# VectorE's order in attention: low halves of transposed groups, and one reciprocal, ahead of the row maximum

## The edit

VectorE's instructions stay the same in number and size; some change places. In steps 1, 2 and 7 of each unit the low half of the step's first group (four blocks, 128x512) is made ahead of the row maximum, and in step 2 also ahead of the rotation's sum. The odd steps' reciprocal is issued ahead of the place of the rotation's sum, which no odd step has, so nothing moves by it. The reciprocal of tile 7 (1024 keys), which stood at the end of the next unit's step 0, now stands ahead of that step's maximum.

```diff
--- before.py
+++ after.py
@@ -91,6 +91,8 @@
 
 T_LAG = 2
 ROPE_LAG = 2
+
+LOW_FIRST_AT = [1, 2, 7]
 
 PAIR_SPLITS_AT = {"o": 13, "v": 25, "k": 21, "q": 23}
 DRAIN_STEPS = 8
@@ -1386,6 +1388,15 @@
                     dve.wait_ge(exp_done, STEPS * q + s + 1)
                     dve.reciprocal(inv_sum[:, s % 4:s % 4 + 1], row_sum[:, s % 4:s % 4 + 1]).then_inc(inv_done, 1)
 
+            def turned_low(q, s, n):
+                i = s % SEQ_TILES
+                count = tile_groups(i)[n][1]
+                dve.wait_ge(pT_high, groups_before(q, s) + n + 1)
+                bank = T_BANK + (GROUPS_AT[i] + n) % 2
+                low(dve, turned_place(i, n, False),
+                    ps[:, bank, 0:P * count].rearrange("p (a b) -> p a b", a=count),
+                    turned_place(i, n, True)).then_inc(pT_ready, 1)
+
             def stats_pair(j):
 
                 c = j // 2
@@ -1439,10 +1450,15 @@
                         dve.wait_ge(y_done, index + 1)
                         need(dve, y_added, index - 3)
                         dve.tensor_tensor(tiles, ps[:, y_bank(p, t - 1, last), :], tiles, ALU.add).then_inc(y_added, 1)
+                    groups = list(copies_of_step(p, t, first))
+                    if t % 2 == 1:
+                        invert_sum(p, t, first)
+                    if t < STEPS and t % SEQ_TILES in LOW_FIRST_AT and groups:
+                        turned_low(*groups.pop(0))
                     turn = rotation_to_end(p, t, first, last)
                     if turn:
                         rope_sum(turn[2], turn[3])
-                    if t % 2 == 1:
+                    if t % SEQ_TILES == 0:
                         invert_sum(p, t, first)
                     if t < STEPS:
 
@@ -1460,14 +1476,8 @@
                         rope_low_part(dve, 2 + t, 0, 2 + t)
                     if first and t == 0:
                         layer_norm_low(2 * CHUNKS - 1, CHUNKS - 1)
-                    for q, s, n in copies_of_step(p, t, first):
-                        i = s % SEQ_TILES
-                        count = tile_groups(i)[n][1]
-                        dve.wait_ge(pT_high, groups_before(q, s) + n + 1)
-                        bank = T_BANK + (GROUPS_AT[i] + n) % 2
-                        low(dve, turned_place(i, n, False),
-                            ps[:, bank, 0:P * count].rearrange("p (a b) -> p a b", a=count),
-                            turned_place(i, n, True)).then_inc(pT_ready, 1)
+                    for group in groups:
+                        turned_low(*group)
                     side = side_work(p, t, first, last)
                     if side and side[0] == "proj":
                         rope_cos(side[2], side[3], misc_bank(t))
@@ -1478,7 +1488,7 @@
                         _, u, c, index = o
                         dve.wait_ge(o_high, index + 1)
                         low(dve, o_place(u, c, False), ps[:, PV_BANK, :], o_place(u, c, True)).then_inc(o_ready, 1)
-                    if t % 2 == 0:
+                    if t % 2 == 0 and t % SEQ_TILES != 0:
                         invert_sum(p, t, first)
                     for kind, at in PAIR_SPLITS_AT.items():
                         if t == at + 1 and (kind == "o" or not last):
```

## The computation

```python
q, k, v = x @ wq, x @ wk, x @ wv                    # 16 heads of 128
q, k = llama_rope(q), llama_rope(k)
logits = einsum('bqnh,bknh->bnqk', q / sqrt(128), k)
logits = where(causal, logits, -1e30)
probs = softmax(logits, axis=-1)
attn = einsum('bnqk,bknh->bqnh', probs, v)
x = x + einsum('bqnh,nhd->bqd', attn, wo)
```

## Baseline

| | |
|---|---|
| time, median of 3 runs | 1512.3 us (1510.45 to 1513.68) |
| the profiled execution: its time, its span | 1511.86 us, 1509.7 us |
| TensorE matmul (PE) busy | 1409.6 us, 93% |
| VectorE (DVE) busy | 1081.3 us, 72% |
| ScalarE (ACT) busy | 907.7 us, 60% |
| GpSimd (POOL) busy | 785.3 us, 52% |
| chain that ended last | PE 74%, DVE 16%, issue 5%, POOL 3%, ACT 2% |
| 600 to 800 us, inside the attention: PE busy | 190.49 us of 200.00, granted clock 1.00 |
| the maximum of the widest tile (1024 keys), two units in a row | starts at 695.01 and 725.55 us |

### Its profile

The page is one execution under the profiler, slowest core; times in us unless marked ns, Lnnn a source line. Parts: engine busy times, 40 slices in busy tenths (PEclk is TensorE's granted clock), DMA queues, the critical chain, the costliest instruction groups (busy, mean ns, idle before and its releaser), DMA issues.

```text
span 1509.7 us, 24037 instructions
## 1 busy us (share of the span) xinstructions
PE 1409.6 (93%) x8164; PEld 1215.8 (81%) x8164; DVE 1081.3 (72%) x2331; ACT 907.7 (60%) x1826; POOL 785.3 (52%) x694
## 2 busy tenths in 40 slices
PE   6999999689999999999999999999999987999998
PEld 4878887578888888888888888888888876878886
DVE  7776776777667777777777777777777776775665
ACT  4544434577667767766766767776776653544433
POOL 4655443355555555555555555555555542655453
PEclk9999999899999999999999999999999999999999
DMA  4000001000000000000000000000000020000000
GB/s 164 1 1 1 1 1 50 21 8 4 20 2 7 22 0 8 22 1 8 23 1 8 22 1 8 1 22 1 8 8 1 2 109 1 1 10 5 14 15 14
DMA packets 11415, 23.29 MB, mean 15 GB/s; under 512 B 928, under 2 KB 5024, under 8 KB 11168
## 3 DMA queue, kind: packets, MB, share of 16 engines
q1 hardware_dynamic: 11296, 21.78, 4.2%
HBM read 19.68 MB, written 2.10 MB: 14 GB/s over the span
## 4 chain that ended last, share of the span: by engine, by line
PE 74%; DVE 16%; issue 5%; POOL 3%; ACT 2%; DMA 0%; DVEq 0%; ACTq 0%; POOLq 0%
PE ps L1507 21%; PE ps L1509 21%; PE ps L1508 21%; PE ps L1893 8%; DVE ps L1452 4%; DVE before_l L337 3%; POOL um_l L337 1%; DVE rot L1374 1%; DVE x_sb L1441 1%; POOL hid_l L337 1%; ACT v_h L922 1%; PE ps L1520 1%; DVE oA_l L337 1%; DVE hid L1152 1%; DVE mixed L1162 1%
## 5 line engine op out<-in xcount | busy, mean ns | idle before, releaser
L698 POOL TENSOR_SCALAR probs<-probs,inv_sum 128x128 f32<-128x128 f32 (+7 forms) x256 | 214.0, 836 | 403.1 <-DVE inv_sum L1387 403.1
L1452 DVE CUSTOM_DVE_ANT_0 ps<-ps,causal 128x128 f32<-128x128 f32 (+7 forms) x256 | 195.1, 762 | 225.1 <-PE ps L1509 224.8
L952 ACT ACTIVATE probs<-ps,neg_max 128x128 f32<-128x128 f32 (+7 forms) x256 | 189.7, 741 | 85.4 <-DVE neg_max L1452 85.3
L1893 PE MATMUL ps<-ident,probs 128*128 128x128 f32 x1152 | 173.0, 277 | 50.7 <-DVE before_l L337 43.0
L337 POOL TENSOR_TENSOR hid_l<-hid,hid_h 128x512 fp32r<-128x512 f32 x80 | 109.5, 1369 | 189.5 <-ACT hid_h L798 189.5
L1893 PEld LDWEIGHTS ps<-ident,probs 128*128 128x128 f32 x1152 | 128.1, 141 | 93.7 <-issue 77.0
L687 POOL TENSOR_TENSOR rot_sin<-swapped,rope 128x512 f32<-128x512 f32 x128 | 165.8, 1295 | 52.8 <-ACT swapped L909 52.8
L1507 PE MATMUL ps<-k_h,q_h 128*128 128x384 f32 (+5 forms) x384 | 151.0, 393 | 0.0
L337 DVE TENSOR_TENSOR own_l<-ps,own_h 128x128 fp32r<-128x128 f32 (+3 forms) x256 | 121.1, 483 | 14.0 <-ACT own_h L932 14.0
L1509 PE MATMUL ps<-k_h,q_l 128*128 128x384 f32 (+5 forms) x384 | 131.0, 341 | 0.0
L1508 PE MATMUL ps<-k_l,q_h 128*128 128x384 f32 (+5 forms) x384 | 130.7, 340 | 0.0
(11 more groups left out here) (201 smaller groups left out, 4396.7 us busy)
## 6 DMA issues: line engine op xcount, KB each, us to landing
w_raw<-attn_w SPq DMA_DIRECT2D x32, 256.0 KB, 2.8
w_in<-ffn_w SPq DMA_DIRECT2D x12, 576.0 KB, 8.5
x_sb<-x_in SPq DMA_DIRECT2D x4, 512.0 KB, 5.7
out<-x_sb SPq DMA_DIRECT2D x3, 512.0 KB, 3.1
rope<-rope_w SPq DMA_DIRECT2D x1, 1024.0 KB, 7.1
w_in<-ffn_w SPq DMA_DIRECT2D x2, 264.0 KB, 3.8
expand_raw<-expand_w SPq DMA_DIRECT2D x2, 256.0 KB, 5.1
out<-x_sb SPq DMA_DIRECT2D x2, 256.0 KB, 2.1
```

The source lines that it names most:

```text
L698: pool.tensor_scalar(probs[s % 4][:, 0:n], probs[s % 4][:, 0:n], inv_sum[:, s % 4:s % 4 + 1], 1.0, ALU.mult, ALU.mult).then_inc(probs_read ...
L952: act.activation(probs[t % 4][:, 0:a * n].rearrange("p (a n) -> p a n", a=a), view, ACT.Exp, bias=neg_max[:, t % 4:t % 4 + 1], scale=-1.0, ...
L1452: dve.tensor_tensor_reduce(out=view, in0=view, in1=causal[:, SEQ - a * n:].rearrange("p (a n) -> p a n", a=a), scale=-SCALE, scalar=HUGE, ...
L1893: ins = pe.transpose(ps[:, bank, P * k:P * k + P], probs[s % 4][:, P * kt:P * kt + P], ident[:])
```

## Forecast, written ahead of the run

TensorE was taken as the attention's bound, with 50.7 us idle ahead of transposes. Of 1.44 us per unit (0.55 plus 0.89), 0.8 us was to remain: 32 x 0.8 = 26 us, or 1486 us, between 1470 and 1505.

## Measured

The kernel needs nearly the same time, 0.39% less.

The changed kernel takes 1506.35 us (median of 6, 1504.80 to 1508.27) beside 1512.23 us before: a ratio of 0.9961, 95% interval 0.9948 to 0.9973. It is faster by 5.9 us, where 26 us were forecast. The profiled execution took 1506.26 us, its span 1504.2 us.

A forecast was written before the change was run, and what follows sets the result against it.

The forecast's parts named there:

- Step 7: Attention, step 7: with the low half ahead of the maximum, 0.55 of the transposes' 0.71 us wait goes.
- Step 2: Attention, step 2: the low half can end a microsecond before 707.80, so the 0.89 us wait goes.
- the way to a slower end: Step 2's maximum, 0.69 us later, puts step 3's transposes 0.3 us late: 10 us more, 1522 us; chance of slower 0.07.
- Step 3: Transposes at 710.98 need a low half done near 710.6, about 0.4 us slack; 0.8 of 1.44 us remains after it.
- Step 1: Low half ahead of the maximum in step 1 of each unit: the prediction gave it no gain or cost of its own.
- The bounds: Limits of the whole gain: 32 x 0.2 us at least, 43 us at most.
- the least gain: Lower limit of the gain, 32 x 0.2 us, where the wait of step 3 closes behind the step.
- The reciprocal: Moving the reciprocals brings the widest tile's scaling forward; TensorE does not wait for it, so they add nothing.

## Afterwards

### Why the direction was right and the size wrong

**Main cause.** The change has one part that pays and two that cost. With the low half ahead of the maximum in step 7 alone the kernel took 1495.46 us, 16.8 us less than before. Step 2 added made it 1500.15 us, and step 1 added to both made it 1506.35 us (each beside its own runs of before: ratios 0.9890, 0.9921 and 0.9961). What TensorE stopped waiting for in step 2 (0.81 us a unit) it waited for in step 3 (0.82 us), because one queue of work on VectorE and ScalarE runs from the value projection of step 7 to the low half `own_l` that step 3 needs. The chain of waits of the changed kernel shows it (start us, us, engine, tile, line; "issue" is time in which the engine waited for nothing that the profile shows; `v_h` is the values' high half, `swapped` are ScalarE's two copies that exchange halves for the rotation, called the swap):

```profile
695.11 0.61 ACT v_h L924
...
699.46 0.59 ACT swapped L910
...
700.07 0.59 ACT swapped L911
...
700.68 0.61 ACT before_h L934
...
701.31 0.04 DVE before_l L339
701.35 0.57 issue
701.92 0.42 DVE ps L1468
...
706.57 0.60 ACT swapped L910
...
707.17 0.59 ACT swapped L911
...
707.79 0.61 ACT own_h L934
```

From 695.11 to 708.40 no piece of it is TensorE's. The maximum of step 1 (L1468, 0.42 us at 701.92) lies in this chain. With step 1 in its old order it ran in VectorE's idle time, while `before_h` was still being copied.

Per unit (32 of them) the forecast was that 0.55 us in step 7 and 0.89 us in step 2 go, that step 3 takes 0.64 us back, and that 0.8 us stays. Measured, the mean step lengths of 22 units in the middle: step 7 gave 0.62 us, step 2 gave 0.81 us, step 3 took 0.82 us and step 1 took 0.37 us, and 0.24 us stayed. The two gains, 1.43 us beside 1.44 us, were met almost exactly; the cost was 0.64 us in the forecast and 1.19 us in the kernel. With the parts of steps 2 and 7 alone, 0.40 us stayed (30.28 to 29.88 us), so half of the forecast was lost without step 1, and step 1 took 0.16 us more.

Point by point:

- **Step 7: right.** Forecast was that the 0.71 us wait goes and 0.55 us is kept, since the second low half stays behind the maximum. Step 7 fell from 4.36 to 3.74 us, by 0.62 us. VectorE had idled 1.47 us ahead of that maximum, so changing the order of the two used time that was free.
- **Step 2: right locally, its size in part by luck, and worth less than nothing.** The 0.89 us wait went, as forecast, but it was read in one unit and stands in every second one only; the units between waited 0.34 us (0.71 us and the mean of these two make 1.33 us, which is the 1.34 us per unit that the page gives, where 0.71 and 0.89 make 1.60). The step fell by 1.05 us in the one kind and by 0.54 us in the other, more than either wait, since the idle time in a bracket is counted from the modelled end of the matmul ahead. The mean of 0.81 us is near 0.89 us because the two errors cancel. Step 3 took 0.82 us back. Against the order with step 7 alone, step 2's part costs 0.18 us per unit: steps 2 and 3 together take 6.27 us in place of 6.10 us. The low half that now comes first pushes the rotation's sum, the maximum and with them the exponential back by 0.61 us; on ScalarE the exponential then ends 0.16 us after the product that the swap needs. That is the way to a slower end that the prediction named; it had the swap delayed by the full 0.69 us, and 0.3 us of cost.
- **Step 3: this is the step that failed.** Its cost was forecast as 0.64 us, because the prediction gave the transposes about 0.4 us of slack, from a low half "done near 710.6". The row of the kernel before at 710.14 us holds two low halves with 0.89 us in all, and 710.6 is where two equal ones would part. The first is the 128x512 one and takes 0.69 us: it ended at 710.83. In the changed kernel a low half that ended at 709.11 released TensorE at 709.25, 0.14 us later; 710.83 plus 0.14 is 710.97, and the transposes stood at 710.98. There was no slack. There was even a hidden wait: with ScalarE's copy made earlier in the kernel before, step 3 fell from 3.29 to 3.05 us and the kernel took 1506.81 us. The profile put no idle time there: it models the end of the matmul ahead, at 710.94, 0.04 us before the transposes. The starts do show it: the transposes started 0.43 us after that matmul, and 0.24 us after it with the copy made earlier.
- **Step 1: missing from the sum, the second failure.** The prediction took no price for the low half ahead in step 1. `before_h` is copied late there (until 701.28), so VectorE's idle time ahead of that low half cannot be used by it; the one 0.42 us maximum behind it delays the second low half. From the end of the swap to the end of that second low half it is 2.15 us after and 1.81 us with step 7 alone, and TensorE's eight transposes take 1.37 us in place of 1.06 us. Step 1 takes 3.14 us; with steps 2 and 7 alone it takes 2.84 us. In the half of the units that make values in step 1, VectorE waits for them anyway (0.36 us with step 7 alone), and step 3 gives the 0.3 us back (30.06 us per unit with or without it); the chain above is from such a unit. In the other half it costs in full: 30.02 us per unit against 29.69 us (means of 11 units of each kind). There VectorE waits for no values: in the unit that makes its scores from 665.83 us on, it has no idle time from step 1's first low half (671.38) to the maximum of step 2 (675.19), so what step 1 adds stays in the queue. Those units are as long after the change (30.02 us) as before (30.03 us), so the whole gain lies in the other sixteen (30.52 to 30.06 us).
- **The bounds: right in kind.** The case named as the least gain was that the wait of step 3 closes behind the step, for 32 x 0.2 = 6.4 us, that is, 1505.9 us. The measured 1506.35 us is close to it, and a range that ended at 1505 us left it out. That the number fits is in part luck: the 0.2 us has no term for step 1, which took 0.16 us of the gain.
- **The reciprocal: right.** Moved alone it gave a ratio of 0.9998 (0.9989 to 1.0007).

Could the wait of step 3 just be removed? With ScalarE's copy of the high half `own_h` put ahead of the swap in the changed kernel it went (4.11 to 3.13 us), and step 5 grew from 4.30 to 5.32 us; the time was 1507.05 us. Loss and gain match in both kinds of unit: step 3 gave 1.08 us and step 5 took 1.13 us in the one, 0.88 and 0.89 us in the other. So that wait by itself is not what sets the unit with steps 1 and 2 changed; that the same queue of VectorE, ScalarE and GpSimd carries it on to step 5 is read from the timeline. The Trainium skill states the frame for this under "PSUM — Partial Sum Buffer", section "Engine vs sequencer instructions": the queues of ScalarE, VectorE and GpSimd are strict FIFO. The traces agree: with the low halves of steps 2 and 7 ahead, a swap whose operand was ready at 703.20 stood behind an exponential until 703.38. Not tried: step 1 with step 7 and without step 2, and step 7 with ScalarE's copy early, in which steps 3 and 5 might both stay short.

### What to carry to other kernels

Before moving an instruction ahead of another, look whether its engine idles ahead of the pair and whether the operand is ready by then. Here step 7 had both and paid, step 1 had idle time but a late operand, and step 2 had no idle time; both cost. Look at more than one unit: a wait read in one (0.89 us) was 0.34 us in the next. A wait that ends on an engine without idle time is a place in a queue; ask which later instruction the queue also feeds, and read the end of that one exactly, taking apart every row that holds more than one instruction. Where a change has several parts, the wait that each removes is no measure of it: here 0.81 us removed in step 2 cost 0.18 us per unit.

### What the runs showed of the hardware

A step can hold a wait that no bracket shows: TensorE's step 3 had none before, and it still fell by 0.24 us when its operand came earlier. The distance from one matmul's start to the next shows it, 0.43 us in place of 0.24 us. VectorE's rotation sum, which takes 0.68 us alone, takes longer beside GpSimd; GpSimd and VectorE at that place in the changed kernel:

```profile
709.08 1.29 POOL L339 TENSOR_TENSOR k_l<-rot,k_h 128x512 fp32r<-128x512 f32 x1
709.82 1.09 DVE L1376 TENSOR_TENSOR rot<-rot,rot_sin 128x512 f32<-128x512 f32 x1
```

It ends at 710.91, 0.54 us after GpSimd's instruction (710.37). With ScalarE's copy early in the changed kernel it took 1.69 us (from 709.72), and ended 0.55 us after GpSimd's (709.57 to 710.86). The Trainium skill says under "SBUF — State Buffer", section "Summary: rules for kernel authors", that a VectorE operation with two SBUF inputs and a GpSimd operation that reads SBUF block each other, the later one until the first is through. The traces agree with VectorE as the later one, in that its end follows GpSimd's by the same 0.54 to 0.55 us whatever its own start.
